# Routing in rounds of four groups in a convolution and mixture-of-experts kernel

## What was changed

The routing of four groups is now one round. The logits of each group go to their seat of a tile for four groups, by one sum out of the bank in place of a copy and an addition. In the round's first following group (u = 0) VectorE chooses the experts of all four groups, in the next (u = 1) it marks them and writes the entries, in the third (u = 2) TensorE counts and VectorE settles the places, and GpSimd writes 16 indirect transfers. Seven rounds go so; the last four groups are routed singly. Settling stands behind layer 0 and before layer 1's edge columns, where it stood at the head of a group. The running count is the seat `mask[:, R]`; ones times the masks of the groups before in the round replaces part of it. The edge columns of layer 1 are added by one operation over 128 partitions and both columns, from a tile that is zero elsewhere. One of two fills of padding rows moves from the sync engine's queue to GpSimd's.

```diff
-            if not (early and g < 2):
-                dve.wait_ge(S["prefix_done"], g - 1)
-                dve.tensor_tensor(cum[:, 1 - par, :], cum[:, par, :], mask[:], ALU.add)
-                step(dve.tensor_tensor(pos[:], bank[7][:, 0:E], region[:], ALU.add))
...
+            def choose(number, many):
+                dve.wait_ge(S["sig_ready"], number)
+                step(dve.tensor_tensor(sc[:, 0:many], sig[:, 0:many], every(biasrow[:], many), ALU.add))
+                land(dve)
+                for r in range(many):
+                    ins = dve.max(top[:, r], sc[:, r])
+                step(ins)
+                dve.reduce_sum(tsum[:, 0:many], top[:, 0:many, 0:TOPK], AX_X)
+                for r in range(many):
+                    ins = dve.max_index(topi[:, r], top[:, r], sc[:, r])
+                step(ins)
+            def mark(home, scatters, many):
+                step(dve.tensor_copy(topf[:, 0:many], topi[:, 0:many, 0:TOPK]))
+                dve.tensor_scalar(tsum2[:, 0:many], tsum[:, 0:many], 1e-20, None, ALU.add)
+                step(dve.tensor_tensor(hot[:, 0:many].rearrange("p r k e -> p (r k) e"), ..., ALU.is_equal))
+                dve.reciprocal(trec[:, 0:many], tsum2[:, 0:many])
+                    dve.reduce_sum(mask[:, 0:many], hot[:, 0:many]..., AX_X).then_inc(S["mask_ready"], 1)
+                if scatters is not None:
+                    dve.wait_ge(S[scatters[0]], scatters[1])
+                step(dve.tensor_copy(entry[:, home, 0:many, :, 0], tok[:, 0:many]...))
+                dve.tensor_tensor(entry[:, home, 0:many, :, 1], top[:, 0:many, 0:TOPK], ..., ALU.mult)
+                dve.tensor_scalar(tok[:], tok[:], float(P * many), None, ALU.add)
+            def settle(number, home, many):
+                dve.wait_ge(S["prefix_done"], number)
+                        step(dve.reduce_sum(msum[:], mask[:, 0:R].rearrange("p r e -> p e r"), AX_X))
+                        dve.tensor_tensor(mask[:, R, :], mask[:, R, :], msum[:], ALU.add)
...
+                step(dve.tensor_tensor(pos[:, 0:many], bank[7][:, 0:many * E]..., every(region[:], many), ALU.add))
+                step(dve.tensor_tensor(hotpos[:, 0:many], hot[:, 0:many], across(pos[:, 0:many], TOPK), ALU.mult))
+                step(dve.reduce_sum(key[:, 0:many], hotpos[:, 0:many], AX_X))
+                step(dve.tensor_copy(key_i[:, 0:many], key[:, 0:many]))
+                dve.tensor_scalar(lane_i[:, 0:many], ...)
+                step(dve.tensor_scalar(col_i[:, 0:many], ...))
+                dve.tensor_tensor(place[:, home, 0:many], ...).then_inc(S["place_ready"], 1)
...
                 if tail < 1:
                     layer0(g + 1)
+                if early and g > LAST:
+                    last = g - LAST
+                    settle(ROUNDS + last - 1, *((2, R) if last == 1 else (last % 2, 1)))
+                elif not early and u == 2:
+                    settle(it + 1, 2, R)
...
-                        for q, w in ((0, 0), (Q - 1, W - 1)):
-                            at = t2[C * q:C * q + C, two, w]
-                            r = dve.tensor_tensor(at, at, edge[C * q:C * q + C, bass.ds(g * NB + 2 * ph, 2)], ALU.add)
-                        step(r)
+                        ends = t2[:, two, 0:W:W - 1]
+                        step(dve.tensor_tensor(ends, ends, edge[:, bass.ds(g * NB + 2 * ph, 2), :], ALU.add))
...
                     dve.wait_ge(S["logits_done"], g)
-                    step(dve.tensor_copy(lpart[:], bank[0][:, E:2 * E]))
-                    dve.tensor_tensor(logit[:], bank[0][:, 0:E], lpart[:], ALU.add).then_inc(S["logit_ready"], 1)
-                    dve.wait_ge(S["sig_ready"], g)
...
+                    dve.reduce_sum(logit[:, 0 if early and g > LAST else seat], bank[0][:, 0:2 * E].rearrange("p (a e) -> p e a", a=2),
+                                   AX_X).then_inc(S["logit_ready"], 1)
+                if stage and early and g >= LAST:
+                    last = g - LAST
+                    choose(ROUNDS + last, 1 if last else R)
...
+                elif not early and u == 0:
+                    choose(it + 1, R)
+                elif not early and u == 1:
+                    mark(2, ("scattered", it * (16 * TOPK * R) + 16), R)
                 if tail < 1 and not (early and g == G - 2):
                     first_in(g + 2, par, None)
...
-                    pe.matmul(bank[7][:, 0:E], tri[:], mask[:], start=True, stop=False)
-                    pe.matmul(bank[7][:, 0:E], ones[:], cum[:, par, :], start=False, stop=True).then_inc(S["prefix_done"], 1)
+                    pe.matmul(bank[7][:, 0:many * E], tri[:], mask[:, 0:many], start=True, stop=False)
+                    for r in range(many):
+                        if r:
+                            pe.matmul(bank[7][:, r * E:many * E], ones[:], mask[:, 0:many - r], start=False, stop=False)
+                        ins = pe.matmul(bank[7][:, r * E:r * E + E], ones[:], mask[:, R], start=False, stop=r == many - 1)
+                    ins.then_inc(S["prefix_done"], 1)
```

More of the change, by code:

```diff
@@ L46, in mk_adaln_ffn @@
     UPK = tuple(2 * b for b in BK)
+    R = 4
+    ROUNDS = G // R - 1
+    LAST = R * ROUNDS
+    assert G % R == 0 and R % 2 == 0
     x_rows = x.rearrange("b c l -> (b c) l")
@@ L68, in mk_adaln_ffn @@
         thresh = sb("thresh", [P, E])
-        tok = sb("tok", [P, 1])
-        tok_i = sb("tok_i", [P, 1], I32)
+        tok = sb("tok", [P, R])
+        tok_i = sb("tok_i", [P, R], I32)
         pad_i = sb("pad_i", [P, 2], I32)
@@ L88, in mk_adaln_ffn @@
         cB = sb("cB", [P, NL, B])
-        edge = sb("edge", [P, B])
+        edge = sb("edge", [P, B, 2])
         own = sb("own", [P, 3, G])
@@ L131, in mk_adaln_ffn @@
         zt = [sb("zt_hi", [P, 2, IC, P], F32R), sb("zt_lo", [P, 2, IC, P], F32R)]
[L133 to L153, removed]
+        logit = sb("logit", [P, R, E])
+        sig = sb("sig", [P, R, E])
+        sc = sb("sc", [P, R, E])
+        top = sb("top", [P, R, 8])
+        topi = sb("topi", [P, R, 8], U32)
+        topf = sb("topf", [P, R, TOPK])
+        tsum = sb("tsum", [P, R])
+        tsum2 = sb("tsum2", [P, R])
+        trec = sb("trec", [P, R])
+        hot = sb("hot", [P, R, TOPK, E])
+        mask = sb("mask", [P, R + 1, E], BF16)
+        msum = sb("msum", [P, E], BF16)
+        pos = sb("pos", [P, R, E])
+        hotpos = sb("hotpos", [P, R, TOPK, E])
+        key = sb("key", [P, R, TOPK])
+        key_i = sb("key_i", [P, R, TOPK], I32)
+        lane_i = sb("lane_i", [P, R, TOPK], I32)
+        col_i = sb("col_i", [P, R, TOPK], I32)
+        place = sb("place", [P, 3, R, TOPK], I32)
+        entry = sb("entry", [P, 3, R, TOPK, 2])
         cnt = sb("cnt", [P, E])
@@ L185, in mk_adaln_ffn @@
                  "logits_done sig_ready mask_ready prefix_done place_ready zt_t zt_hi zt_lo down_done "
-                 "o_ready h_written0 h_written1 o_written0 o_written1 scattered0 scattered1 "
+                 "o_ready h_written0 h_written1 o_written0 o_written1 scattered scattered0 scattered1 "
                  "lists_loaded count_done table_ready ids_ready logit_ready "
@@ L266, in of_matrices, with scored @@
             return big[:, at:at + m].rearrange("p t q c -> p (t q c)") if src is None else bank[src][:, 0:m * P]
+        def scored(g, u):
+            if isinstance(g, int):
+                return 1 if g > LAST else R if g >= R and g % R == 0 else 0
+            return R if u == 0 else 0
         block = ctx.enter_context(nc.Block())
@@ L288, in _ @@
             sp.wait_ge(S["consts_done"], 1)
-            for n in range(PAD // P):
-                sp.dma_start(h_rows[T + P * n:T + P * n + P, :], zrow[:]).then_inc(S["fill_written"], 16)
+            sp.dma_start(h_rows[T:T + P, :], zrow[:]).then_inc(S["fill_written"], 16)
             sp.dma_start(lists.rearrange("(p n) w -> p n w", p=P), all_lists[:]).then_inc(S["fill_written"], 16)
@@ L347, in _ @@
             body(G, 0, None, tail=2)
-            sp.wait_ge(S["scattered0"], 16 * TOPK * (G // 2))
-            sp.wait_ge(S["scattered1"], 16 * TOPK * (G // 2))
+            sp.wait_ge(S["scattered"], 16 * TOPK * R * ROUNDS + 16)
+            for par in range(2):
+                sp.wait_ge(S[f"scattered{par}"], 16 * TOPK * (R // 2))
             sp.dma_start(all_lists[:], lists.rearrange("(p n) w -> p n w", p=P)).then_inc(S["lists_loaded"], 16)
@@ L376, in _ @@
                                pattern=[[1, P]], channel_multiplier=-1).then_inc(S["iota_done"], 1)
-            pool.wait_ge(S["fill_written"], 16 * (PAD // P + 1))
+            pool.wait_ge(S["fill_written"], 16 * 2)
+            pool.dma_start(h_rows[T + P:T + 2 * P, :], zrow[:]).then_inc(S["scattered"], 16)
             assert PAD // P == 2
@@ L382, in _, with scatter @@
                 pool.dma_start(out[T + P * n:T + P * n + P, :], zrow[:]).then_inc(S[f"b_added{n}"], 16)
-            def scatter(g, par):
-                pool.wait_ge(S["place_ready"], g + 1)
```

(142 more changed lines are left out.)

2 lines of the change are left out of this document (1 added, 1 removed).

## What the kernel has to compute

```
x: (128, 32, 512), cond: (128, 64)
h = x
for typ in ('same', 'upsample', 'same', 'downsample'):     # 3 taps, 32 -> 32 channels
    s = cond @ mod_w.T + mod_b                             # a scale per sample and channel
    weight = SCALE * w * s ; weight *= rsqrt(sum(weight**2) + EPS)
    h = conv(h, weight) + b                                # upsample: then a blur; downsample: a blur first
rows = h.reshape(4096, 512)
scores = sigmoid(rows @ gate_w.T) + bias                   # 16 experts
topk_w, topk_idx = top_k(scores, 4) ; topk_w /= sum(topk_w) + 1e-20
out = sum over the 4 experts e of topk_w * (silu(rows @ Wg[e].T) * (rows @ Wu[e].T)) @ Wd[e].T
out += silu(rows @ Sg.T) * (rows @ Su.T) @ Sd.T            # the shared expert
return x + out
```

## The kernel as it stood

| what | value |
|---|---|
| time of the profiled execution | 1308.28 us |
| its span in the trace | 1306.6 us |
| busy: PE, DVE, ACT, POOL | 1197.9, 855.4, 495.2, 569.8 us |
| 300 to 400 us (first stage): busy PE, DVE, ACT, POOL | 92.25, 79.70, 48.73, 25.24 us, granted clock 1.00 |
| 580 to 600 us (between the stages): busy PE, DVE | 1.28, 13.13 us |
| 700 to 1300 us (second stage): busy PE | 591.09 us of 600 |
| VectorE in one group: settling the places, `cum` to `place` | 304.09 to 305.70 us |
| the same instructions one group later begin at | 320.86 us |
| TensorE waits for `x_hi` of layer 3 (L837), 100 to 540 us | 9.8 us in 27 waits |
| an edge operation of layer 1 (L806), 32x2 | 151 ns, four per group |

### One profiled run, no edit

How to read it: one execution, slowest core, us unless ns; L and a number is a source line. 1 busy time by engine, 2 the same in 40 slices (tenths; PEclk the granted TensorE clock), 3 DMA queues, 4 the chain that set the end, 5 groups by cost and what they waited for, 6 DMA issues and landing times. The chain is left out here.

```text
span 1306.6 us, 23741 instructions
## 1 busy us (share of the span) xinstructions
PE 1197.9 (92%) x5685; PEld 936.2 (72%) x5686; DVE 855.4 (65%) x2457; ACT 495.2 (38%) x1087; POOL 569.8 (44%) x844
## 2 busy tenths in 40 slices
PE   4699999999999999955999999999999999999996
PEld 3577777776777777744778777787777778778774
DVE  8487878887887877764565565555556665555653
ACT  4354444544444444422232232323224332222331
POOL 0022222222222222324666656566666566566654
PEclk9799999999999999976999999999999999999998
DMA  4355444444444444404756565665656765555554
GB/s 152 90 157 150 128 127 129 127 127 126 127 128 127 129 129 128 115 25 129 155 136 127 105 150 108 150 110 101 158 104 156 185 148 115 111 105 105 106 104 78
DMA packets 115059, 162.24 MB, mean 124 GB/s; under 512 B 22880, under 2 KB 72096, under 8 KB 113504
## 3 DMA queue, kind: packets, MB, share of 16 engines
q0 software_dynamic: 35616, 74.08, 29.5%
q1 hardware_dynamic: 78128, 87.93, 23.4%
q10 hardware_dynamic: 1296, 0.01, 0.1%
HBM read 73.28 MB, written 55.18 MB: 98 GB/s over the span
## 5 line engine op out<-in xcount | busy, mean ns | idle before, releaser
L388 POOL DMA_INDIRECT lists<-entry,place x128 | 133.8, 1046 | 433.1 <-DVE place L792 401.9
L202 PE MATMUL bank<-wup_hi,xt_hi 128*128 128x512 f32 x680 | 272.2, 400 | 5.7 <-issue 4.0
L202 PE MATMUL bank<-wup_lo,xt_hi 128*128 128x512 f32 x680 | 270.6, 398 | 0.0
L420 POOL DMA_INDIRECT out_rows<-yb,sid x140 | 226.9, 1621 | 83.5 <-DVE yb L967 58.6
L406 POOL DMA_INDIRECT xg<-h_rows,gid x140 | 143.4, 1024 | 149.6 <-PE bank L1166 89.7
L209 PE MATMUL bank<-wup_hi,xt_lo 128*128 128x512 f32 x680 | 192.8, 405 | 0.0
L612 ACT ACTIVATE sg<-bank 128x256 f32<-128x256 f32 x138 | 52.9, 383 | 301.1 <-PE bank L209 284.0
L954 DVE TENSOR_TENSOR z<-sg,bank 128x256 f32<-128x256 f32 x138 | 58.0, 421 | 161.0 <-ACT sg L612 153.4
L202 PEld LDWEIGHTS bank<-wup_hi,xt_hi 128*128 128x128 f32 x680 | 128.9, 190 | 42.7 <-issue 12.3
L202 PE MATMUL bank<-x_hi,cwt_hi 128*128 128x512 f32 (+1 forms) x352 | 140.0, 400 | 15.9 <-DVE x_hi L837 12.1
L202 PE MATMUL bank<-wdn_hi,zt_hi 128*128 128x512 f32 x340 | 148.8, 438 | 4.0 <-ACT zt_hi L548 2.6
(11 more groups left out here) (197 smaller groups left out, 1950.0 us busy)
## 6 DMA issues: line engine op xcount, KB each, us to landing
x<-x1p SPq DMA_DIRECT2D x256, 64.0 KB
x<-x1p SPq DMA_DIRECT2D x256, 63.8 KB
wraw<-in_Wup SPq DMA_DIRECT2D x11, 1024.0 KB
xraw<-in_x SPq DMA_DIRECT2D x32, 256.0 KB, 2.6
xbase<-in_x SPq DMA_DIRECT2D x32, 256.0 KB
h_rows<-hrow SPq DMA_DIRECT2D x128, 64.0 KB
out_rows<-orow SPq DMA_DIRECT2D x32, 256.0 KB, 2.0
wdraw<-in_Wdn SPq DMA_DIRECT2D x11, 512.0 KB
```

Source lines behind the costliest of these rows:

```text
L202: r = pe.matmul(dst, lhs[a if data_moves else 0], rhs[0 if data_moves else a], start=n == 0 and a == 0, stop=False)
L388: pool.indirect_dma_start(out=lists, out_offset=bass.IndirectOffsetOnAxis(ap=place[:, par, k:k + 1], axis=0), in_=entry[:, par, k, :], in_ ...
L420: pool.indirect_dma_start(out=out, out_offset=bass.IndirectOffsetOnAxis(ap=sid[:, u, :], axis=0), in_=yb[:, u, :], in_offset=None, compute ...
```

## On the chip

Change in run time: +5.3%.

The kernel after takes 1379.2 us (median of 8 runs, 1375.1 to 1380.5) against 1309.7 us; the ratio is 1.053 (95% interval 1.0515 to 1.0546). The profiled execution has a span of 1381.5 us against 1306.6 us.

The account below looks back on a forecast made before the run. TensorE was taken to pace the first stage. Saving 1.0 us less 0.3 us, net 0.7 us in each of 28 groups, gives 20 us, put at 18 us for the stacking transfers: 1291 us, range 1281 to 1302.

Parts of the forecast that it names:

- The forecast way to the other side: First stage: sixteen chained stacking transfers from one queue become the pace, settling stalls each round 3 us; 1313 us, slower 0.05.
- TensorE paces the stage, and VectorE's routing delays the input's low half and the output sum: First stage: TensorE busy 92% of 16.9 us groups; waiting for the low half costs it 0.72 us each.
- 1.0 us saved per group: Layer 0's end: the low-half wait goes and transposes start when their input is ready, at best 1.2 us earlier.
- 0.3 us given back for the settling: Before layer 2's input: settling four groups' places, about 2 us, loses TensorE some 1.2 us in one group of four.
- 0.7 us net, 20 us in all: First stage: saving less settling cost, in each of 28 groups; second half untouched, last four groups save little.
- The transfers of layer 1's input, which now land barely in time, take back a few us: Before layer 1: stacking transfers land barely before needed and may take back a few us, so 18 us is forecast.

## Looking back

### Why the prediction was wrong

The forecast was 1291 us, 18 us less than before; measured were 1379.2 us, 70 us more.

**The main cause of the outcome.** The change makes GpSimd send the sixteen small indirect transfers of a round in one unbroken run (one every 1.27 us, 21 us in all) where it had sent four in each group. During such a run the semaphore increments of TensorE are held back: in one round layer 3's came 10.9 us and layer 0's 13.2 us after the last product, and in all seven rounds layer 0's came 2.4 to 3.0 us after the run had ended. ScalarE and VectorE wait for them, then TensorE for those. It costs 13.5 us a round, by (379.5 - 311.8) / 5 from the same five rounds of the kernel after and of the one with pauses between the transfers, and there are seven rounds. With the transfers of four groups in one run, and nothing else of the change, the kernel before went from 1308.0 to 1396.0 us (one run); with a pause of some 2 us after every fourth transfer and nothing else altered, the kernel after went from 1379.2 to 1289.3 us.

**The step that failed** is one that the prediction took without saying so: that GpSimd's transfers, being far from its limit (25 us busy of 100) and waited for by nobody, may be sent in any grouping; it put the cost of that at nothing. The slower side that it described was another: sixteen transfers of the sync engine, which bring layer 1's input, becoming the pace, with a chance of 0.05. Nor had the trace of the kernel before shown GpSimd's transfers to be harmless. Of TensorE's 67 recorded increments in the last part of its fours (from 3.5 us after their start to 0.8 us after their end) 65 came late, by up to 0.94 us, and of the 265 others one did. That trace held no longer run in the first stage, so it did not give the size for sixteen, but it gave a reason to ask.

**TensorE paces the stage, and VectorE's routing delays the input's low half and the output sum: right.** The wait for that half fell from 19.4 us to 0.5 us between 100 and 540 us, and the transposes start 0.42 us after their input in place of 1.19 us. A group took 16.5 us on average, not quite the 16.9 us that was said.

**1.0 us saved per group, 0.3 us given back for the settling, 0.7 us net, 20 us in all: the way was right, the sizes were not all.** The settling of four groups' places cost TensorE 1.4 us a round (8.2 us in six waits), where 1.2 us had been said. With pauses after every fourth transfer, four groups take (311.8 / 5) = 62.4 us in place of 66.2 us: 0.95 us per group net. Part of this surplus is luck. TensorE's wait for the input of layer 3, 9.8 us in 27 groups before and not in the sum, fell to 0.7 us as well. In the kernel before it came from the fours: with its transfers moved to one run in four groups, its groups without a transfer have no such wait. On the other side, what follows layer 3 of the last group took 745.4 us instead of 741.9 us. So the 1289.3 us of that kernel, 19.4 us under the kernel before timed beside it, is near the 18 us forecast in part because these two misses offset each other.

**The transfers of layer 1's input, which now land barely in time, take back a few us: hardly.** One wait of 2.8 us for them stands in the trace of the kernel after, in the fourth group.

**The forecast way to the other side** was 1313 us, by those transfers becoming the pace and a settling that stalls each round by 3 us. Neither came, and the loss was 70 us where it had been put at 4 us.

**What stays open.** Why the increments are held is not shown. It is not the amount of data, nor are the DMA engines taken: from 384 to 388 us, within a hold, they moved 1 to 2 GB/s in the trace. It is not the number of transfers in a round alone either, for with a pause after each fourth of the sixteen TensorE had no wait over 1.4 us. The Trainium skill, "DMA: Bandwidth & Descriptors", section "Why a DMA increments its semaphore by 16 and not by 1", says that for a transfer issued by GpSimd all 16 engines post their increment, whatever its shape. The trace agrees: each of these transfers leaves 16 packets of 64 bytes and 16 of 4 bytes, and the run of sixteen shown above has 256 of the latter. Whether those increments, or GpSimd's own work on the transfers, stand in the way of TensorE's, no run here tells apart.

### What to carry to other kernels

Batching work to save small operations on one engine also batches what that work sets off: ask of every transfer, on whatever idle engine, how many will now go out in a row, and which waits fall into that time. When an engine waits for a semaphore long after the product it hangs on is over, compare the time of the increment with the end of the product, and look for what stands across the whole delay on the other engines. Do so in the kernel before too, ahead of the change: the delay of a microsecond there was the one of thirteen here. Here a wait for a landing after every fourth of GpSimd's indirect transfers was enough; a wait after each one cost 28 us more than that (1317.2 against 1289.3 us).

### What the runs showed of the hardware that I had not expected

- A run of indirect transfers from GpSimd held back most of TensorE's semaphore increments, from about 4 us after its start (3.4 us at the earliest) and until at most 1.6 us after the end of four, 2.4 us after eight and 3.2 us after sixteen. Fours made them late by up to 2.1 us (0.94 us in the kernel before), sixteens by up to 15.6 us in the kernel after and 17.4 us in the kernel before with its transfers in sixteens. Eights cost 6.1 us each, sixteens 12.4 to 13.5 us.
- What a four costs depends on which product ends in its last microseconds. In the kernel before it was layer 2, and TensorE waited 9.8 us in 27 groups for layer 3's input behind it. Where it was the logits, in the kernel after with fours about a group apart, no wait of TensorE is put down to them.
- Held increments can go out together: three in 0.11 us, for work that TensorE did over more than 13 us.
- The profile's pages put such a wait down to "remote" or "issue", and TensorE looks idle, not slow. The granted clock fell to the lower level, 1.2 GHz, from 389.8 to 400.0 us, after TensorE had had nothing to do since 384.9 us: a consequence of the hold, and no cause of it.
